# GpSimd's order in the convolution stage: all outer products first, then nine pieces of layer 0's weight split

**Profile.** The page is one execution under the profiler, slowest core; times in us unless marked ns, Lnnn a source line. Parts: engine busy times, 40 slices in busy tenths (PEclk is TensorE's granted clock), DMA queues, the critical chain, the costliest instruction groups (busy, mean ns, idle before and its releaser), DMA issues.

```text
span 391.0 us, 7732 instructions
## 1 busy us (share of the span) xinstructions
PE 363.2 (93%) x2320; PEld 328.5 (84%) x2320; DVE 265.4 (68%) x703; ACT 165.4 (42%) x361; POOL 203.2 (52%) x263
## 2 busy tenths in 40 slices
PE   0699996999999999999999999998899999999997
PEld 0444435998998999899999999897899999999996
DVE  4599997565687787869788786868445545444543
ACT  1275001263552737263462727454245262634522
POOL 2599996586626454553636444884323223241321
PEclk9999995899999999999999999999899999999999
DMA  5994100910000000000000031000000000000000
GB/s 166 338 422 151 38 0 14 418 47 3 0 2 1 2 0 0 0 0 0 0 0 0 0 125 66 1 2 0 15 1 15 1 13 13 0 13 0 13 14 14
DMA packets 6852, 18.66 MB, mean 48 GB/s; under 512 B 528, under 2 KB 4784, under 8 KB 6192
## 3 DMA queue, kind: packets, MB, share of 16 engines
q1 hardware_dynamic: 6832, 18.41, 13.0%
HBM read 17.34 MB, written 1.07 MB: 47 GB/s over the span
## 4 chain that ended last, share of the span: by engine, by line
PE 58%; DVE 14%; issue 10%; ACT 9%; POOL 4%; DMA 3%; DVEq 1%; POOLq 0%; ACTq 0%
PE U L709 27%; PE DN L732 12%; PE HT L624 5%; PE U L651 4%; PE U L655 4%; PE U L653 4%; ACT L537 2%; DVE sb_ L1045 2%; POOL hw L382 2%; PE M L624 2%; DVE mask L954 2%; DMA taps_with_d<-padded 2%; DVE av L1011 1%; ACT hT_hi L544 1%; POOL w_lo L417 1%
## 5 line engine op out<-in xcount | busy, mean ns | idle before, releaser
L382 POOL TENSOR_TENSOR hw<-av,g 128x384 f32<-128x384 f32 (+2 forms) x88 | 69.8, 794 | 124.4 <-DVE av L1011 53.9
L537 ACT ACTIVATE sil<-U 128x384 f32<-128x384 f32 (+2 forms) x88 | 41.0, 466 | 165.8 <-PE U L709 129.2
L1011 DVE TENSOR_TENSOR av<-sil,U 128x384 f32<-128x384 f32 (+2 forms) x88 | 45.6, 518 | 51.6 <-ACT sil L537 34.1
L732 PE MATMUL DN<-w_hi,hT_hi 128*128 128x256 f32 x248 | 69.9, 310 | 0.5 <-POOL w_lo L417 0.5
L732 PE MATMUL DN<-w_lo,hT_hi 128*128 128x256 f32 x248 | 62.6, 281 | 0.0
L1016 DVE TENSOR_TENSOR hT_lo<-HT,hT_hi 128x384 fp32r<-128x384 f32 (+1 forms) x88 | 46.4, 527 | 12.2 <-ACT hT_hi L544 11.9
L709 PE MATMUL U<-w_hi,xT_hi 128*128 128x384 f32 (+1 forms) x192 | 50.0, 342 | 0.0
L709 PE MATMUL U<-w_lo,xT_hi 128*128 128x384 f32 (+1 forms) x192 | 48.1, 332 | 0.0
L732 PEld LDWEIGHTS DN<-w_hi,hT_hi 128*128 128x128 f32 x248 | 46.8, 189 | 0.8 <-POOL w_lo L417 0.8
L732 PEld LDWEIGHTS DN<-w_lo,hT_hi 128*128 128x128 f32 x248 | 47.1, 190 | 0.0
L732 PE MATMUL DN<-w_hi,hT_lo 128*128 128x256 f32 x248 | 44.5, 284 | 2.2 <-DVE hT_lo L1016 2.2
(11 more groups left out here) (125 smaller groups left out, 644.0 us busy)
## 6 DMA issues: line engine op xcount, KB each, us to landing
w_raw<-in_w SPq DMA_DIRECT2D x4, 1600.0 KB, 15.0
w_raw<-in_w SPq DMA_DIRECT2D x4, 880.0 KB, 9.0
tz<-taps_with_d SPq DMA_DIRECT2D x4, 512.0 KB, 5.2
w_raw<-in_w SPq DMA_DIRECT2D x4, 384.0 KB, 4.6
xs<-in_x SPq DMA_DIRECT2D x2, 512.0 KB, 5.1
cr<-in_ctx_rev SPq DMA_DIRECT2D x2, 512.0 KB, 5.6
ct<-in_ctx_t SPq DMA_DIRECT2D x1, 1024.0 KB, 6.5
out_x<-xs SPq DMA_DIRECT2D x8, 128.0 KB, 1.7
```

The costliest lines, as they stand in the source:

```text
L382: pool.tensor_tensor(hw[:, par, 0:width].rearrange("p (e h) -> p e h", e=experts), av[:, 0:width].rearrange("p (e h) -> p e h", e=experts) ...
L537: act.activation(sil[:, 0:width], U[par][:, 0, 0:width], ACT.Silu).then_inc(sil_ok, 1)
L732: mm = pe.matmul(DN[:, 0:C], h[:, par, k * P:(k + 1) * P], w(low, c * KT + k), start=(c == 0 and i == 0), stop=(c == chunks - 1 and i == l ...
L1011: dve.tensor_tensor(av[:, 0:width], sil[:, 0:width], U[par][:, 1, 0:width], ALU.mult).then_inc(av_ok, 1)
```

**Starting point.**

| | us |
|---|---|
| median of 3 executions | 392.48 (392.42 to 392.61) |
| the profiled execution | 392.75 |
| its span in the trace | 391.0 |
| PE busy | 363.2 (93%) |
| DVE busy | 265.4 (68%) |
| POOL (GpSimd) busy | 203.2 (52%) |
| ACT busy | 165.4 (42%) |

**Computes.**

```python
# layer 0, mixer: B=2.., L=256 channels, H=16 heads of 8 rows
kv = jnp.einsum('bhil,bhjl->bijhl', k_, v_)          # k_ = v_ = context: the outer products z
y = jnp.fft.irfft(jnp.fft.rfft(kv, n=2*L) * kernel_f, n=2*L)[..., :L]
out = y + kv * D[None, None, None, :, None]
out = jnp.einsum('bijhl,bhil->bjhl', out, q_)        # q_ = layernorm(x)
x = x + jnp.tanh(g_xattn[0]) * out
# layer 0, experts
x = x + jnp.tanh(g_ffn[0]) * _L0_ffn_ref(_layernorm(x), ...)   # shared expert + top 6 of 64
# layer 1: a wkv recurrence and a mixture of 8 experts, each again on _layernorm(x)
```

**Patch.** One constant changes. NPZ is the number of pieces of the low parts that GpSimd makes in each pass of the loop over groups, and it also sets where the row of pieces behind the loop begins. With 0 the loop holds outer products only, and pieces 0 to 8 follow the last of them, nine instead of six in a row, ahead of rstd(0). Their number, size and order among themselves stay the same.

```diff
 NP0 = 16
 PC0 = W0 // NP0
-NPZ, NPL = 1, 7
+NPZ, NPL = 0, 7
```

**Outcome.** Change in run time: +1.2%.

The changed kernel takes 397.12 us (396.04 to 398.08, four executions) against 392.55 us (392.42 to 392.81, four executions) of the kernel before: ratio 1.0115, 95% interval 1.0088 to 1.0142, so 3.5 to 5.6 us slower. The profiled execution took 397.22 us, its span is 395.5 us (before: 392.75 and 391.0).

What follows compares the result with a forecast made beforehand. TensorE was taken to pace the convolution, GpSimd the path behind it through rstd(0). Added work of 5.53 us, less 1.28 us idle and about 0.1 us earlier start, gives 4.1 us over 392.5 us; forecast 396.5 us, range 395.6 to 397.3 us.

Steps and rivals of the forecast that it cites:

- The outer products don't end sooner: Convolution stage: last pair waits for the third group's last product, ending at about 49.6 us against 49.8 us before.
- The other outcome named: Convolution loop: outer products end 5.5 us earlier, time stays at 392.5 us; chance of within 0.2%: 0.05.
- The sum: GpSimd's row ahead of rstd(0): 5.53 us more work, less 1.28 us idle and about 0.1 us earlier start: 4.1 us.
- the slack: GpSimd's idle time just before rstd(0) in the kernel before, 1.28 us, taken off the added work.
- Nothing gives it back: From the first up product on: order stays and TensorE is nearly always busy, so the 4.1 us delay remains.
- the clock's rise: TensorE around the first up product, clock at half (0.53 granted): its rise may shift some tenths of a microsecond, either way.

Runs made afterwards that it cites:

- the changed kernel's second trace: The changed kernel run once more with nothing altered, for a second trace: 397.03 us, ratio 1.0103 to the kernel before.

**Why the prediction was right.**

**The cause.** GpSimd works in program order, and rstd(0), which the whole experts' stage waits for, stood behind nine pieces of the weight split instead of six. VectorE waited 3.9 us for its result rs before the normalisation xn, where it hadn't waited before. With the loop as it was, but nine pieces ahead of rstd(0), the kernel took 396.95 us (392.62 us for the kernel before, run beside it), the same loss with nothing moved out of the convolution; with the loop emptied, but only six pieces ahead of rstd(0) and the other three not made on GpSimd at all, it took 392.90 us (392.95 us; ratio 1.0001, 0.9986 to 1.0016). So the row's length is the main cause, and the emptied loop isn't one.

**The outer products don't end sooner.** The forecast held the last pair back until the convolution had read the buffers of the group before, so that it would end at about 49.6 us. That is what happened: eleven pairs waited 5.8 us in all for the convolution, and the last one ended at 50.2 us, which is 49.6 us without the 0.57 us by which the whole convolution ran later in that trace. The loop's freed 5.5 us went into those waits. The other outcome named, pairs that end 5.5 us earlier and a time that stays, didn't come about, for this reason.

**The sum.** It was three pieces of 1.84 us, less 1.28 us of idle time ahead of rstd(0), less 0.1 us: 4.1 us, for rstd(0) and then for the first up product. Counted from VectorE's last product of the convolution, rstd(0) began 4.1 us later in the changed kernel (8.35 us behind that product, 4.29 us before), xn 3.95 us later in one trace and 3.92 us in another, the first up product 4.1 us later in both, and the span's end 3.9 and 4.2 us later. That the slack counts once was seen with one piece moved instead of three: xn waited 0.2 us there.

**Nothing gives it back.** From the first up product on TensorE is nearly always busy, and its distance to the span's end stayed within 0.15 us (323.8 us before, 323.6 and 323.9 us in the two traces of the changed kernel). The forecast let the longer idle time shift the clock's rise by some tenths of a microsecond either way. The granted clock was about half around the first up product in either kernel (0.53 and 0.50), and the first two up products together took 5.9 us before, 5.8 us in one trace of the changed kernel and 6.3 us in the other. But they also took 6.2 us with the short idle time back, in the kernel with six pieces ahead of rstd(0) and an empty loop, so the tenths are there without a longer idle time. The chain of the changed kernel's second trace, then of that kernel:

```profile
72.22 6.29 PE U L709 x24
```

```profile
67.45 6.20 PE U L714 x24
```

**The half microsecond beyond.** The sum gave 396.6 us (392.5 + 4.1), the forecast said 396.5 us, and 397.12 us was measured. The medians differ by 4.57 us, the path explains 3.9 to 4.2. The two traces of the changed kernel had the convolution's end 0.57 and 0.94 us later than the one trace of the kernel before, but the kernel with an unchanged loop had it 0.49 us later too, and the kernel with the emptied loop and six pieces 0.22 us. It arises in the first 18 us, ahead of the first instruction that differs, which speaks for scatter; whether any of it belongs to the change isn't settled. The interval of the loss, 3.5 to 5.6 us, holds 3.9 us. The forecast had no term for this half microsecond: that the median still fell inside the range, 0.2 us below its upper end, is in part luck, and one of the four executions (398.08 us) lies above the range.

**What to carry to other kernels.**

Filler work on an engine that is "only half busy" belongs where that engine would otherwise wait, and not in one row ahead of the small instruction that opens the next stage: look for the one short operation on it that the path needs, and for the idle time just ahead of that operation, since that idle time is the slack. Work that was taken out of this loop, whose passes another engine paces, bought nothing: the pace stayed and the gaps became waits. And when such work is moved elsewhere, look at what runs beside it there: the kernel with rstd(0) put back behind six pieces, and the other three beside the router, was still 2.4 us slower than before, of which its trace shows 1.2 us behind the convolution.

**What the runs showed of the hardware.**

VectorE's operations can last until the end of a GpSimd operation beside them, and the profile books that as busy time, not as a wait. With four 1.9 us pieces beside the router, its comparison eq took 2.10 us instead of 0.56 us. The normalisation xn, 0.41 us when nothing of the kind runs on GpSimd, took 1.84 us in the kernel before: it began at 62.80 us, 0.2 us behind the start of a piece (62.60 to 64.47 us), and ended at 64.63 us. Both kernels pay that (1.84 us before, 1.96 us in the changed kernel), so it is 0.1 us of the loss at most. The router's first step sc took 0.20 us without a piece beside it (with nine pieces ahead of rstd(0) and none behind xT_low(0)) and 1.16 us with one. Not every operation is held: the router's reciprocal and its maximum took 0.55 and 0.23 us in the kernel before, where they ran beside a piece, and the same where they didn't.

The Trainium skill, "SBUF — State Buffer", section "SBUF: two separate sides", says that the port pair shared by VectorE and GpSimd is "an exclusive lock, not a bandwidth split": of a GpSimd operation and a VectorE operation that has two SBUF inputs (which counts only where the GpSimd operation reads SBUF) or runs in a two-port mode, the one that starts first holds it for its whole instruction and the other blocks. The trace agrees: eq has two SBUF inputs, started at 71.36 us, 0.2 us behind a piece (71.14 to 73.05 us), and ended at 73.46 us, 0.4 us behind that piece's end, and the next piece, recorded from 73.00 us, took 2.20 us instead of 1.9 us. No run here shows the port itself, nor whether sc and xn, which have one tensor in SBUF as input beside scalars, ran in a two-port mode.
